# GpSimd stages the chunks of x in four fixed places, and TensorE's first convolution becomes a loop of four chunks

## What was changed

GpSimd multiplies each chunk by one into one of four places of a new tile `stage`, and copies the 32 partitions x 514 elements that lie below a pair into `below_x`. TensorE reads only these, so a pass over four chunks has the same addresses every time, and its code is one loop over images around one loop over four chunks, with branches for the few products at an image's turn. A slot of x is free for the next load once it is staged. To make room the ring has 18 slots instead of 20, `squared` and the per-image statistics have one buffer, and the mixed weights are made in `w_next` and copied to the single `w32` in two halves. The rows beyond an image's ends come in other arrays of the same size.

```diff
-SPARE = 4
+SPARE = 2
-LEAD = 4
+LEAD = 2
+PLACES = 4
+PAIR = 24
+BEGUN = 2 * PAIR
...
+        stage = sb("stage", [P, PLACES, G * WP])
+        edges = sb("edges", [2 * T, 2, WP])
+        below_x = edges[0:T]
+        ends_x = edges[T:2 * T]
-        squared = sb("squared", [P, 2, CW])
+        squared = sb("squared", [P, CW])
-        w32 = sb("w32", [P, 2, TAPS])
+        w32 = sb("w32", [P, TAPS])
+        w_next = sb("w_next", [P, TAPS])
...
+                def stage_chunk(b, c, odd):
+                    pool.wait_ge(conv_done, (b * (KC // 2) + c // 2) * PAIR + (BEGUN - PAIR))
+                    copied = nc.gpsimd.tensor_tensor(stage[:, c % PLACES, :], xs[:, slot_of(c, odd), :], one.to_broadcast([P, G * WP]),
+                                                     ALU.mult)
...
+                def stage_below(b, d, odd):
...
+                    nc.gpsimd.tensor_tensor(below_x[:, d % 2, :], of, ones_at.to_broadcast([T, WP]), ALU.mult).then_inc(below_staged, 1)
...
                 def image(b, odd, left):
...
+                    for d in range(KC // 2):
+                        if d < KC // 2 - 1:
+                            for c in (2 * d + 2, 2 * d + 3):
+                                stage_chunk(b, c, odd)
+                            stage_below(b, d + 1, odd)
+                        elif left > 0:
+                            stage_chunk(b + 1, 0, 1 - odd)
+                            window_sums(b + 1, 1 - odd)
+                            stage_chunk(b + 1, 1, 1 - odd)
+                            stage_below(b + 1, 0, 1 - odd)
+                        if left > 0 and d < KC // 2 - 1:
+                            for i in (2 * d + 2, 2 * d + 3):
+                                differences(b + 1, i, 1 - odd)
...
-                    act.wait_ge(range_done, n + (AHEAD - 1))
+                    act.wait_ge(range_done, n + AHEAD)
...
+                def place(d, h, q):
+                    return stage[:, d % 2 * 2 + h, q * WP:(q + 1) * WP]
...
+                def pair_of_chunks(b, j, e, more):
+                    n = b * KC + 4 * j + 2 * e
+                    d = b * (KC // 2) + 2 * j + e
+                    pe.wait_ge(even_weights, b + 1)
+                    pe.wait_ge(staged, n + 2)
+                    pe.wait_ge(y_done, n + (AHEAD - 1))
+                    settled()
+                    evens(e, 0)
+                    if e == 0:
+                        with pe.If(j == 0):
+                            pe.wait_ge(base_ready, b + 1)
+                            pe.wait_ge(y_done, n + AHEAD)
+                            centres(b)
...
+                    evens(e, 1)
+                    pe.wait_ge(below_staged, d + 1)
+                    pe.wait_ge(odd_weights, b + 1)
+                    pe.wait_ge(bias_ready, b + 1)
+                    pe.wait_ge(y_done, n + AHEAD)
+                    settled()
+                    odds(e, 0)
+                    if more:
+                        with pe.If(j == KC // 4 - 1):
+                            pe.wait_ge(y_done, n + (AHEAD + 1))
+                            if e == 0:
+                                group_means(b + 1)
+                            else:
+                                mean_sums(b + 1)
+                    pe.wait_ge(firsts_done, 16 * d + 16)
+                    settled()
+                    odds(e, 1)
-                with pe.Fori(0, B // 2 - 1) as g:
-                    image(2 * g, 0, 2)
-                    image(2 * g + 1, 1, 2)
-                image(B - 2, 0, 1)
-                image(B - 1, 1, 0)
+                with pe.Fori(0, B - 1) as b:
+                    with pe.Fori(0, KC // 4) as j:
+                        for e in range(2):
+                            pair_of_chunks(b, j, e, True)
...
+                def switch_even(b):
+                    dve.wait_ge(conv_done, b * (KC // 2) * PAIR + (BEGUN - 16))
+                    nc.vector.tensor_copy(w32[:, 0:3 * T], w_next[:, 0:3 * T]).then_inc(even_weights, 1)
```

More of the change, by code:

```diff
@@ L37, with conv_preact_pair @@
 IMAGE_LINKS = 25
-def conv_preact_pair(nc, x, ends, w_experts, fc, columns, w_int8, consts, out):
+def conv_preact_pair(nc, x, ends, first_end, w_experts, fc, columns, w_int8, consts, out):
     f32, bf16 = mybir.dt.float32, mybir.dt.bfloat16
@@ L67, in conv_preact_pair @@
         xs = sb("xs", [P, SLOTS, G * WP])
-        ends_x = sb("ends_x", [2 * T, 2, 2, WP])
+        stage = sb("stage", [P, PLACES, G * WP])
+        edges = sb("edges", [2 * T, 2, WP])
+        below_x = edges[0:T]
+        ends_x = edges[T:2 * T]
         y = sb("y", [P, 2, CW])
-        squared = sb("squared", [P, 2, CW])
-        q16 = xs[:, SLOTS - 2:, :].rearrange("p s w -> p (s w)").bitcast(bf16).rearrange("p (u w) -> p u w", u=RING * G)
+        squared = sb("squared", [P, CW])
+        q16 = stage[:, 0:2, :].rearrange("p s w -> p (s w)").bitcast(bf16).rearrange("p (u w) -> p u w", u=RING * G)
         we = sb("we", [P, E, TAPS])
-        w32 = sb("w32", [P, 2, TAPS])
-        w_ints = squared[:, 0, 0:TAPS1]
+        w32 = sb("w32", [P, TAPS])
+        w_next = sb("w_next", [P, TAPS])
+        w_ints = squared[:, 0:TAPS1]
         w8 = sb("w8", [P, TAPS1], bf16)
-        no_row = sb("no_row", [P, WP], bf16)
         cst = sb("cst", [P, 5 * P + TAPS + 2 * C])
@@ L156, in conv_preact_pair @@
         x_in = sems("x_in", RING)
-        ends_in = sems("ends_in", 2)
+        ends_in = sem("ends_in")
+        staged = sem("staged")
+        below_staged = sem("below_staged")
         mid_out = sems("mid_out", 2)
@@ L220, in load_x, with load_ends @@
                     sp.dma_start(xs[:, slot_of(c, odd), :], x[b, c]).then_inc(x_in[i % RING], 16)
-                def load_ends(b, odd):
-                    sp.dma_start(ends_x[:, odd, :, :], ends[b]).then_inc(ends_in[odd], 16)
+                def load_ends(b):
+                    sp.dma_start(ends_x, ends[b]).then_inc(ends_in, 16)
                 for u in range(RING):
@@ L231, in _ @@
                 sp.dma_start(we[:], w_experts).then_inc(experts_in, 16)
-                load_ends(0, 0)
-                load_ends(1, 1)
+                sp.dma_start(ends_x[:, 0, :], first_end).then_inc(ends_in, 16)
                 for i in range(LEAD):
                     load_x(1, i, 1)
+                sp.wait_ge(staged, 2)
+                for c in range(2):
+                    load_x(1, c + LEAD, 1)
+                load_ends(0)
                 def store(b, d, e):
@@ L260, in image @@
                         store(b, d, 0)
[L262 to L268, removed]
-                                    load_x(b + 2, c - (KC - LEAD), odd)
[L270 to L275, removed]
+                        if left > 0 or d < KC // 2 - 1:
+                            sp.wait_ge(staged, b * KC + 2 * (d + 2))
+                        for c in (2 * d + 2, 2 * d + 3):
+                            if left == 0 or (left == 1 and c >= KC):
+                                if c % KC < 2 and c >= KC:
+                                    sp.wait_ge(mid_out[c % 2], SENT[c % 2] * (KC // 2 + 1))
+                                if left == 1 or c < KC:
+                                    sp.dma_start(xs[:, c % KC, 0:CW], mid_chunks[c % KC]).then_inc(first_in, 16)
+                            elif c < KC - LEAD:
+                                load_x(b + 1, c + LEAD, 1 - odd)
+                            elif c < KC:
+                                if left > 1:
+                                    load_x(b + 2, c - (KC - LEAD), odd)
+                            else:
+                                load_x(b + 2, c - KC + LEAD, odd)
+                        if d == KC // 2 - 1 and left > 0:
+                            load_ends(b + 1)
                         store(b, d, 1)
@@ L321, in differences @@
                     rows = rows_of(chunk_of(i), odd)
-                    nc.gpsimd.tensor_tensor(diff[:, odd, i * G:(i + 1) * G, :], rows[:, :, 0:2], rows[:, :, W:W + 2],
+                    nc.gpsimd.tensor_tensor(diff[:, i * G:(i + 1) * G, :], rows[:, :, 0:2], rows[:, :, W:W + 2],
                                             ALU.subtract).then_inc(diff_done, 1)
@@ L358, in _ @@
                 quarter_ones = ones[:, 0:4].rearrange("p (t s) -> p t s", t=2)
+                def stage_chunk(b, c, odd):
+                    pool.wait_ge(conv_done, (b * (KC // 2) + c // 2) * PAIR + (BEGUN - PAIR))
+                    copied = nc.gpsimd.tensor_tensor(stage[:, c % PLACES, :], xs[:, slot_of(c, odd), :], one.to_broadcast([P, G * WP]),
+                                                     ALU.mult)
+                    if c > 0:
+                        copied.then_inc(staged, 1)
+                        return
+                    copied.then_inc(end_step, 1)
+                    pool.wait_ge(end_step, b + 1)
+                    pool.wait_ge(ends_in, b * 16 + 16)
+                    nc.gpsimd.tensor_tensor(stage[0:T, 0, 0:WP], ends_x[:, 0 if isinstance(b, int) and b == 0 else 1, :],
```

(127 more changed lines are left out.)

54 lines of the change are left out of this document (25 added, 29 removed).

## What the kernel has to compute

```python
# x: 16 images x 16 channels x 512 x 512, f32
x = x + _L0_conv_ref(_gn(x), ...)   # pooled -> softmax -> kernels mixed per image -> 3x3 conv, reflect padding, + bias
x = x + _L1_conv_ref(_gn(x), ...)   # scale_input = max|.| / 128; round, clip; 3x3 conv, zero padding; * scales + bias
```

## The kernel as it stood

| | before |
|---|---|
| median of 3 runs | 3347.13 us (3332.28 to 3359.69) |
| profiled execution, its own time | 3336.75 us |
| its span | 3335.0 us |
| TensorE busy, whole span | 2881.6 us (86%) |
| VectorE busy | 2560.1 us (77%) |
| ScalarE busy | 1580.6 us (47%) |
| GpSimd busy | 122.2 us (4%), 454 instructions |
| TensorE's mean granted clock | 0.974 |
| instruction queue q8 | 5.03 MB in 307 packets; from 2000 us on 0.03 MB in 2 packets |
| queue of the kernel's own transfers | 1080.77 MB |

### One profiled run, no edit

One profiled execution on the slowest core, in us unless ns is written; L12 is line 12 of the kernel. 1 busy time (PEld: TensorE's weight loads), 2 busy tenths in 40 slices (PEclk: granted clock), 3 DMA queues, 4 the chain that ended last, 5 costly groups with the idle time before them and its releaser, 6 DMA issues.

```text
span 3335.0 us, 110094 instructions
## 1 busy us (share of the span) xinstructions
PE 2881.6 (86%) x46406; PEld 1079.1 (32%) x46406; DVE 2560.1 (77%) x2823; ACT 1580.6 (47%) x1057; POOL 122.2 (4%) x454
## 2 busy tenths in 40 slices
PE   2998998998998989998999968888888888888887
PEld 1333333333333333333333323333322322222222
DVE  7676666766776766775777359999998988888887
ACT  1555554554555555555555544444443333333333
POOL 0000000000000000000000000000000000000000
PEclk9999999999999999999999989999999999999999
DMA  8888888888988888888898858999999999999998
GB/s 307 302 298 278 283 301 268 293 303 269 303 307 272 300 287 270 296 286 275 302 307 270 278 194 350 425 426 410 407 403 384 381 382 382 382 381 380 380 379 332
DMA packets 194910, 1086.54 MB, mean 326 GB/s; under 512 B 29264, under 2 KB 29264, under 8 KB 96208
## 3 DMA queue, kind: packets, MB, share of 16 engines
q1 hardware_dynamic: 194512, 1080.77, 89.2%
HBM read 543.78 MB, written 536.87 MB: 324 GB/s over the span
## 4 chain that ended last, share of the span: by engine, by line
PE 53%; DMA 20%; DVE 12%; issue 10%; ACT 3%; SPq 1%; POOL 1%; DVEq 0%; ACTq 0%; POOLq 0%
PE acc L483 26%; PE acc L465 20%; DMA xs<-mid 17%; DVE xs L828 4%; PE acc L579 4%; DVE y L813 4%; ACT y L431 3%; DMA xs<-in_x 2%; DVE bn L622 2%; PE acc L594 1%; PE acc L584 1%; DVE maxs L705 1%; SPq L290 1%; POOL rstd L327 0%; ACT y L395 0%
## 5 line engine op out<-in xcount | busy, mean ns | idle before, releaser
L483 PE MATMUL acc<-xs,w 32*32 32x512 f32 x24480 | 950.5, 599 | 88.7 <-PE acc L483 49.1
L622 DVE BATCH_NORM_STATS2 bn<-xs 128x6 f32<-128x512 f32 x1024 | 630.5, 680 | 468.1 <-DMA xs<-in_x 465.8
L431 ACT ACTIVATE y<-xs,q_bias,q_scale 128x2048 f32 x256 | 536.1, 2095 | 829.1 <-DMA xs<-mid 732.8
L579 PE MATMUL acc<-xs,w 128*128 128x512 bf16 x3072 | 749.3, 395 | 151.9 <-DVE xs L828 143.1
L395 ACT ACTIVATE y<-acc,y_bias 128x2048 f32<-128x2048 f32 x256 | 503.5, 1967 | 760.3 <-PE acc L483 488.2
L465 PE MATMUL acc<-xs,w 64*32 64x512 f32 x12192 | 764.5, 609 | 27.4 <-issue 26.5
L828 DVE SCALAR_TENSOR_TENSOR xs<-acc,out_scale,xs 128x1024 f32 (+1 forms) x512 | 642.2, 1279 | 52.9 <-PE acc L594 50.5
L705 DVE TENSOR_REDUCE maxs<-squared 128x2048 f32 (+1 forms) x256 | 581.7, 2272 | 88.2 <-ACT squared L400 83.5
L483 PEld LDWEIGHTS acc<-xs,w 32*32 32x32 f32 x24480 | 402.4, 103 | 612.0 <-issue 540.4
L400 ACT ACTIVATE squared<-y,minus_mean 128x2048 f32<-128x2048 f32 x256 | 512.7, 2003 | 31.8 <-ACT y L395 5.8
L579 PEld LDWEIGHTS acc<-xs,w 128*128 128x128 bf16 x3072 | 287.3, 100 | 611.7 <-issue 304.6
(11 more groups left out here) (95 smaller groups left out, 426.4 us busy)
## 6 DMA issues: line engine op xcount, KB each, us to landing
xs<-in_x SPq DMA_DIRECT2D x256, 1028.0 KB, 7.7
xs<-mid SPq DMA_DIRECT2D x256, 1024.0 KB, 14.2
out<-xs SPq DMA_DIRECT2D x256, 1024.0 KB, 12.3
mid<-y SPq DMA_DIRECT2D x256, 512.0 KB, 5.8
mid<-y SPq DMA_DIRECT2D x256, 256.0 KB
mid<-y SPq DMA_DIRECT2D x512, 128.0 KB
ends_x<-in_ends SPq DMA_DIRECT2D x16, 257.0 KB, 9.2
squared<-in_w_int SPq DMA_DIRECT2D x1, 864.0 KB, 4.9
```

What stands on the lines that cost most here:

```text
L431: nc.scalar.activation(y[:, u % 2, :], xs[:, j * RING + u, 0:CW], ACT.Identity, scale=q_scale[:, bass.ds(b, 1)], bias=q_bias[:, bass.ds(b, ...
L483: made = nc.tensor.matmul(acc[quadrant(2 - 2 * (q // 2) + (h ^ t % 2)), at:at + W], w32[quadrant(r), odd, (3 + dx) * T:(4 + dx) * T], rows ...
L579: nc.tensor.matmul(acc[:, at(a)], w8[:, tap:tap + P], far(a)[:, dx:dx + W], start=(dx == 0), stop=(dx == 2))
L622: last = nc.vector.bn_stats(bn[:, odd, i * G + a, :], rows[:, a, 1:W + 1])
```

## Measured

New time over old: 0.9703, so faster.

The changed kernel takes 3247.28 us (median of 4 runs, 3240.82 to 3251.27) against 3346.24 us of the kernel before in the same rounds: a ratio of 0.9703, 95% interval 0.966 to 0.9746. It is faster by about 99 us; the forecast was 147 us.

The account below looks back on a forecast made before the run. TensorE was taken to pace the first convolution, with transfers nearly as long: about 102 us an image undisturbed, 108 expected, so 16 x 9 = 144 us less, second stage unchanged. Predicted 3,200 us, range 3,130 to 3,330.

Parts of the forecast that it names:

- The forecast's floor: First convolution on TensorE: an undisturbed pair of chunks takes 12.57 us, eight pairs 100.6 us, about 102 with small products.
- The 16 us above the floor: First convolution: 117.8 us an image held 16 us of TensorE stalls, read as code loading; not all would return.
- the 108 us an image: First convolution after the change: expected time per image, with transfers of about 101 us nearly as long as TensorE.
- the second stage: The stage after the first convolution, with short loops and 0.03 MB of instruction queue traffic: expected unchanged.
- the 144 forecast: First convolution: expected saving of 16 x 9 = 144 us over the images.
- The copies: GpSimd, two chunks and one row set a pair: hidden while each takes under about 5 us; 4.5 us by the skill.
- 7 us as the way to a slower kernel: GpSimd copies beside busy transfers: pair about 15.5 us, image 124 us, kernel 3,445 us; slower by over 1% had chance 0.16.
- VectorE's room: First convolution: VectorE, at a share of 0.67, has room.
- The single `squared` buffer: First convolution: the one squared buffer ties VectorE to ScalarE; no size given.

## Looking back

### Why the forecast was right in direction and too large

**The main cause is shown: TensorE's code stays loaded.** With one pass of the first convolution four chunks long, TensorE's instruction queue moves 0.21 MB instead of 5.03 MB. The stalls without a named cause fall from 53.0 + 32.2 us of pure idle (100 to 1,800 us, besides rounds drawn out in their midst) to 4.0 us, and the kernel goes from 3346 to 3247 us. With everything else of the change kept and only that loop written out for a whole image, 5.24 MB move again and the kernel takes 3489 us; with a loop of eight chunks it is 5.77 MB and, in one run, 3584 us. The loop written out is 4.4% slower than the kernel before. What part of that the copies, the smaller ring and the single buffers have is not shown, since it also jumps back after every image instead of every second one. The short loop takes 7% off it, from 3489 to 3247 us.

The Trainium skill, "Runtime: NRT & Kernel Launch", section "Instruction fetch mechanics", gives TensorE room for 2,048 instructions. A pass of 1,152 fits into that and one of 2,304 does not, and the runs agree with both. The section also says that a taken branch stalls when its target lies outside the current window of two pages, of 256 instructions each. A pass of 1,152 is longer than that, yet TensorE's longest wait of this kind was 0.9 us, so here the measurement decides. The same section says that kernels prefer full unrolling where possible; here the measurement decides otherwise too, 3489 us written out against 3247 us in the loop.

**The forecast's floor was right.** It put an undisturbed pair of chunks at 12.57 us and an image at about 102 us with the small products; pairs inside an image take 12.55 to 12.60 us after the change. The 16 us above the floor, which it read as waits for nothing that the profile names, were such idle time only in part. That idle time is 53.0 + 32.2 + 4.0 us over some 14.4 images, 6 us an image, and the longest wait was 6.6 us. Part of the rest lies in drawn-out rounds, such as one of 6.55 us instead of 5.40.

**The mis-sized term is the 108 us an image.** The forecast expected 6 us above that floor, because transfers would become nearly as long as TensorE's work. Measured were 110.9 us. Inside an image transfers hold nothing up; what is left lies at the turn from one image to the next. There TensorE waited, from 100 to 1,800 us, 68.0 us in 15 waits for the statistics of the next image (`spread`, 4.5 us each) and 28.5 us in 14 waits for its biases (2.0 us each). The round of matmuls behind the first wait then ran at a lower clock, 4.85 and 5.32 us instead of 3.40 in two turns looked at.

Two things make up the wait for `spread`. One is a transfer after all: at each of the 15 turns VectorE's last statistics waited 2.07 to 2.97 us for their chunks of x, 39.7 us together. The turn at 942.30 us (changed kernel):

```profile
935.72 4.93 DVE L700 BATCH_NORM_STATS2 bn<-xs 128x6 f32<-128x512 f32 x8 [2.07 <-DMA xs<-in_x]
```

The other is the change's own order. TensorE now reaches the product for the group means some 6.5 us earlier, 8.75 us into the last pair but one instead of 2.7 us into the last pair. At the turn at 1,053 us, VectorE had `spread` ready 13.4 us after the start of that last pair but one (1053.13 - 1039.78). The old place comes 12.55 + 2.74 = 15.3 us after it, so there TensorE would not have waited for it. The stalls of the kernel before had not merely hidden this wait: that kernel waited only 2.6 us in 4 waits for `spread`, and with the image written out, all stalls back, it was 55.6 us in 13 waits.

```profile
PE acc L491 <- DVE spread L645: 2.6, 4, 1.0
```

The chain behind the product also became longer. From the product's start to the mixed weights took 7.3 us before (992.09 to 999.38) and 13.8 us in the changed kernel (942.30 to 956.06), as VectorE now has one more maximum in between and a small product that waits for GpSimd's copy. Before:

```profile
999.71 2.29 DVE L705 TENSOR_REDUCE maxs<-squared 128x2048 f32 x1 [0.33 <-DVE w L685]
```

Changed:

```profile
946.84 2.29 DVE L792 TENSOR_REDUCE maxs<-squared 128x2048 f32 x1 [1.05 <-ACT squared L469]
...
955.19 0.87 DVE L763 SCALAR_TENSOR_TENSOR w_next<-we,route,w_next 128x192 f32<-128x192 f32 x2
```

With the mean and variance closed two chunks earlier, so that neither the load nor the last statistics stood in the chain, nearly all of the first wait went, and the kernel fell only to 3220 us, as the variance, GpSimd's window sums and `y` were waited for instead. No run puts the product back to its old place, so how much of the wait would only move on stays open.

**What the forecast put at nothing: the second stage.** It was to stay unchanged, and between its first and its last matmul with 128 x 128 weights it took 1369.9 us in the changed kernel against 1357.4 us before, 12.5 us longer (one profiled execution each; 1,363 to 1,371 us in the four other kernels). The first stage gave 102 us of the 144 forecast. Why the second stage is longer stays open.

**The copies were priced soundly.** The forecast needed each under about 5 us and named 7 us as the way to a slower kernel. They take 3.61 us, and with half of each chunk copied the pairs still take 12.55 us. What it did not see is that they delay VectorE at the turn: a product of 24 elements, 0.19 us before, takes 2.4 us on average beside a copy. By the Trainium skill, "GPSIMD Engine Reference", section 3.1, a sum of two tiles with 2,048 elements takes 4.5 us; here a product with one column broadcast, 2,056 elements, takes 3.61 us, and the measurement decides.

**VectorE's room was read rightly, its order was not.** Its wait for the loads of x went from 451.4 to 44.7 us (100 to 1,800 us), with each slot refilled once staged. But 39.7 of the 44.7 us stand right ahead of the product that TensorE waits for. The single `squared` buffer ties VectorE to ScalarE, as forecast: its waits for ScalarE's squares went from 5.5 to 312.9 us, most of them inside the images, where TensorE's pairs run undisturbed.

### What to carry to other kernels

Where an engine streams thousands of unrolled instructions, compare the bytes of its instruction queue with the code's size and look for idle time named issue in the midst of like instructions; fixed addresses that allow a short loop can be worth a copy on an idle engine. Check that a whole pass fits, since here a loop that was too long came out worse than none. Once such stalls were gone, the next limit was not the busiest engine but the chain of load, statistics and small steps at an image's turn, which the change had lengthened and TensorE now asked for earlier. Sum such a chain, in the new order, before forecasting.

### What the runs showed of the hardware

**A copy on GpSimd blocks some of VectorE's instructions whole, and others not at all.** Timeline of the changed kernel:

```profile
1059.10 3.62 POOL L388 TENSOR_TENSOR stage<-xs,cst 128x2056 f32<-128x2056 f32 x1 [1.03 <-PE acc L552]
1060.76 2.00 DVE L749 TENSOR_TENSOR ballots<-group_votes,rstd 128x24 f32<-128x24 f32 x1
```

The small product ends at 1062.76 us, 0.04 us behind the copy's end at 1062.72 us. Over the 16 images it has a median of 2.32 us against 0.185 us before. A `TENSOR_SCALAR` of 3 elements behind it (`logit`, its second input a column in SBUF) takes 0.66 us instead of 0.23 and ends 0.03 us behind GpSimd's next copy. Statistics (678 ns against 680) and the maximum (2279 against 2272) run beside copies unhindered. The Trainium skill, "SBUF — State Buffer", section "SBUF: two separate sides", describes a port pair that GpSimd and VectorE's instructions with two SBUF inputs lock against each other for a whole instruction; the trace agrees, as the blocked ones (`ballots`, and with half copies `w_next`) have two SBUF inputs and the maximum and statistics one.

**Behind such idle time TensorE's clock is lower.** Windows view, first the changed kernel behind its wait of 4.66 us, then the kernel before behind its stall of 3.66 us, then the image written out, behind its stall of 5.38 us:

```profile
1053.80:1058.60 4.80, 4.80 (x97) 1.78 (x97) 3.58 (x10) 2.10 (x2) 2.17 (x2) 0.67 0.88 274
```

```profile
1008.30:1012.80 4.50, 4.47 (x49) 1.43 (x49) 1.24 (x1) 0.93 (x2) 0.00 (x0) 0.62 0.99 326
```

```profile
1089.00:1094.00 5.00, 4.97 (x48) 1.27 (x48) 2.37 (x4) 0.00 (x0) 2.53 (x3) 0.50 0.98 344
```

The granted clock is 0.67, 0.62 and 0.50, so part or all of these stretches is at the lower level, 1.2 GHz, against 1.00 (2.4 GHz) in undisturbed pairs. With the stall of 5.38 us about 2.4 us more are lost: the 48 matmuls behind it take 5.25 us instead of 2.81.
